# A decoder layer: the causal mask of self-attention added by VectorE instead of by a TensorE product

## The diff under test

The mask product of each head (identity times a bf16 mask, which also opened the accumulation in the bank) is taken out; the two score products of a head now write their columns themselves. VectorE, once it has the scores of a group, adds the f32 mask to the two diagonal blocks of all four heads in PSUM in one instruction (112 partitions x 896 elements, the mask repeated over the heads), waits for that to end by a semaphore, and takes the maxima as before. The bf16 copies of identity and mask go.

```diff
@@ VectorE
             def maxima(g, gp):
                 dve.wait_ge(scores_psum, g + 1)
+                diagonal = scores[0:T, :, T:3 * T]
+                nc.vector.tensor_tensor(diagonal, diagonal, mask[:].unsqueeze(1).to_broadcast([T, G, 2 * T]),
+                                        ALU.add).then_inc(masked, 1)
+                dve.wait_ge(masked, g + 1)
                 nc.vector.tensor_reduce(neg_max[gp][:, G:2 * G], scores[0:T, :, 0:2 * T], AX_X, ALU.max, negate=True)
                 nc.vector.tensor_reduce(neg_max[gp][:, 0:G], scores[0:T, :, 2 * T:3 * T], AX_X, ALU.max,
                                         negate=True).then_inc(max_ready, 1)
@@ VectorE, before the first sequence
-                    nc.vector.tensor_copy(identity_bf[:], identity[0:T, 0:T]).then_inc(consts_ready, 1)
-                    nc.vector.tensor_copy(mask_bf[:], mask[:]).then_inc(consts_ready, 1)
@@ TensorE, group_scores
-                if isinstance(g, int) and g == 0:
-                    pe.wait_ge(consts_ready, 2)
-                else:
+                if not (isinstance(g, int) and g == 0):
                     pe.wait_ge(exp_ready, g)
                 for h in range(G):
-                    mm(scores[0:T, h, T:3 * T], identity_bf[:], mask_bf[:], start=True, stop=True,
-                       skip_group_check=True)
                     q, k = stacked[c // 2][:, h, 0, c % 2, :], stacked[c // 2][:, h, 1, c % 2, :]
-                    mm(scores[0:T, h, 0:2 * T], q[:, T:2 * T], k, start=False, stop=True, skip_group_check=True)
-                    last = mm(scores[0:T, h, 2 * T:3 * T], q[:, 0:T], k[:, 0:T], start=False, stop=True,
+                    mm(scores[0:T, h, 0:2 * T], q[:, T:2 * T], k, start=True, stop=True, skip_group_check=True)
+                    last = mm(scores[0:T, h, 2 * T:3 * T], q[:, 0:T], k[:, 0:T], start=True, stop=True,
                               skip_group_check=True)
                 last.then_inc(scores_psum, 1)
```

More of the change, by code:

```diff
@@ L80, in self_attention @@
         identity, x_in, y, bn, mean_var, rstd, rs_tmp, newton = norm
-        identity_bf = sb("identity_bf", [T, T], BF16)
         mask = sb("mask", [T, 2 * T], F32)
-        mask_bf = sb("mask_bf", [T, 2 * T], BF16)
         cos = sb("cos", [128, 2 * S], F32)
@@ L126, in self_attention @@
         folded_ready = sem("folded_ready")
-        consts_ready = sem("consts_ready")
         w_hi_ready = sem("w_hi_ready")
@@ L150, in self_attention @@
         scores_psum = sem("scores_psum")
+        masked = sem("masked")
         max_ready = sem("max_ready")
```

## The program it belongs to

```python
scores = jnp.einsum('bhqd,bhkd->bhqk', q, k) / jnp.sqrt(jnp.float32(HD))
causal = jnp.tril(jnp.ones((S, S), dtype=bool))[None, None]
scores = jnp.where(causal, scores, NEG_INF)
probs = jax.nn.softmax(scores, axis=-1)
attn = jnp.einsum('bhqk,bhkd->bhqd', probs, v)
...
x = x + _L0_attn_ref(_layernorm(x, axis=-1), L0_attn_w_qkv, L0_attn_w_out)
x = x + _L0_xattn_ref(_layernorm(x, axis=-1), ctx_1024, L0_xattn_Wq, L0_xattn_Wk, L0_xattn_Wv)
x = x + _L0_ffn_ref(_layernorm(x, axis=-1), L0_ffn_w_gate, L0_ffn_w_up, L0_ffn_w_down)
```

## Where the time went without the edit

| what | value |
|---|---|
| median of the measured runs | 1461.22 us |
| the profiled execution: its own time, its span | 1462.07 us, 1460.3 us |
| TensorE (PE) busy, share of the span | 1394.7 us, 96% |
| VectorE (DVE) busy | 977.3 us, 67% |
| ScalarE (ACT) busy | 810.1 us, 55% |
| GpSimd (POOL) busy | 500.5 us, 34% |
| mean granted TensorE clock, share of full | 0.978 |

### One profiled run, no edit

The page is one execution under the profiler, slowest core; times in us unless marked ns, Lnnn a source line. Parts: engine busy times, 40 slices in busy tenths (PEclk is TensorE's granted clock), DMA queues, the critical chain, the costliest instruction groups (busy, mean ns, idle before and its releaser), DMA issues. The chain is left out here.

```text
span 1460.3 us, 30018 instructions
## 1 busy us (share of the span) xinstructions
PE 1394.7 (96%) x10322; PEld 1113.3 (76%) x10322; DVE 977.3 (67%) x1953; ACT 810.1 (55%) x2099; POOL 500.5 (34%) x802
## 2 busy tenths in 40 slices
PE   6899999999999998879999999999996999999998
PEld 5788888888888886469999999999984455555553
DVE  5455565655666554358677767776764889889895
ACT  3566666666666666344444344434431666666665
POOL 5677777777777775200000100010000111111110
PEclk9899999999999999979999999999998999999998
DMA  7666766666666667177755665566425311221111
GB/s 217 160 146 166 182 163 162 167 167 167 167 167 167 163 168 213 43 212 204 232 176 184 219 198 168 181 222 200 155 95 177 112 65 65 73 78 65 65 65 44
DMA packets 110376, 220.43 MB, mean 151 GB/s; under 512 B 12832, under 2 KB 44048, under 8 KB 110320
## 3 DMA queue, kind: packets, MB, share of 16 engines
q1 hardware_dynamic: 110320, 219.70, 52.7%
HBM read 132.61 MB, written 28.31 MB: 110 GB/s over the span
## 5 line engine op out<-in xcount | busy, mean ns | idle before, releaser
L374 ACT ACTIVATE sa_probs<-sa_scores,sa_neg_max 112x224 f32<-112x224 f32 x256 | 119.0, 465 | 122.2 <-DVE sa_neg_max L499 122.2
L289 POOL TENSOR_TENSOR sa_probs<-sa_probs,sa_rsums 112x896 f32<-112x896 f32 x64 | 107.7, 1683 | 109.2 <-DVE sa_rsums L504 109.2
L42 POOL TENSOR_TENSOR rs_tmp<-mean_var,newton 112x2 f32<-112x2 f32 x32 | 6.3, 198 | 389.9 <-DVE mean_var L1217 384.6
L508 DVE COPY sa_probs_t<-sa_turned 112x336 f32<-112x336 f32 x128 | 64.2, 502 | 109.7 <-PE sa_turned L691 109.7
L1618 ACT ACTIVATE ff_gate<-ff_gate_psum,ff_scale_gate 128x512 f32<-128x512 f32 x112 | 74.3, 688 | 102.4 <-PE ff_gate_psum L1815 94.9
L1815 PE MATMUL ff_gate_psum<-ff_gate_w,ff_y_t 128*128 128x512 bf16 x448 | 116.4, 383 | 5.6 <-DMA ff_up_w<-w_ternary 5.5
L1821 PE MATMUL ff_up_psum<-ff_up_w,ff_y_t 128*128 128x512 bf16 x448 | 115.9, 381 | 0.0
L42 POOL TENSOR_TENSOR tile_tmp<-tile_mean_var,tile_newton 128x1 f32<-128x1 f32 x28 | 5.4, 191 | 320.2 <-DVE tile_mean_var L1662 261.6
L1343 PE MATMUL ca_bank<-ca_pt_hi,ca_ctx_hi 125*128 125x224 f32 x384 | 106.3, 277 | 1.5 <-DVE ca_pt_lo L1262 1.5
L691 PE MATMUL sa_turned<-identity,sa_probs 112*112 112x112 f32 x768 | 97.8, 264 | 9.8 <-ACT sa_probs_t L383 7.0
L1840 PE MATMUL ff_down_psum<-ff_down_w,ff_h_t 128*128 128x512 bf16 x448 | 104.1, 386 | 1.5 <-ACT ff_h_t L1627 1.5
(11 more groups left out here) (184 smaller groups left out, 4378.5 us busy)
## 6 DMA issues: line engine op xcount, KB each, us to landing
sa_stacked<-sa_parts SPq DMA_DIRECT2D x512, 112.0 KB, 2.3
ca_ctx_t_raw<-in_context_t SPq DMA_DIRECT2D x32, 750.0 KB, 7.9
ca_ctx_raw<-in_context SPq DMA_DIRECT2D x32, 750.0 KB
sa_w_raw<-in_w_pieces SPq DMA_DIRECT2D x16, 768.0 KB, 5.2
ca_w_piece<-in_w_pieces SPq DMA_DIRECT2D x16, 768.0 KB, 5.0
x_in<-in_x SPq DMA_DIRECT2D x16, 448.0 KB, 4.2
sa_x_res<-in_x SPq DMA_DIRECT2D x16, 448.0 KB, 4.8
x<-sa_x_out SPq DMA_DIRECT2D x16, 448.0 KB, 5.7
```

The costliest lines, as they stand in the source:

```text
L289: nc.gpsimd.tensor_tensor(probs[gp][:, :, 0:2 * T], probs[gp][:, :, 0:2 * T], late, ALU.mult)
L374: nc.scalar.activation(probs[gp][:, h, 0:2 * T], scores[0:T, h, 0:2 * T], ACT.Exp, bias=neg_max[gp][:, G + h:G + h + 1], accum_out=sums[gp ...
L508: nc.vector.tensor_copy(probs_t[gp][:, h, :], turned[1][0:T, 0:3 * T]).then_inc(turned_dve, 1)
```

## On the chip

The changed kernel takes 1497.19 us in the median (1494.1 to 1498.6), the kernel before beside it 1461.44 us. The profiled execution took 1498.1 us, its span is 1496.3 us.

What follows compares the result with a forecast made beforehand. TensorE was taken to bound steady self-attention, with ScalarE's waits speaking against the change. Losses of 0.9, 1.1 and twice 0.2 us made about 2.4 us a sequence, 36 us over 15: 1495 us, slower, range 1477 to 1513 us.

Steps and rivals of the forecast that it cites:

- The sum: Steady self-attention: about 2.4 us lost a sequence, saved products already taken off, and 36 us over 15 steady sequences.
- The distribution: Loss by group of a sequence: 0.9 us in the first, 1.1 in the second, a net 0.2 in each other two.
- The price of the addition: One VectorE addition per group over 896 PSUM elements, between scores and maxima: 1.09 us, 1.14 us with its semaphore wait.
- The step on what the removed products are worth: TensorE's weight loads: each head's mask load holds up the next by 0.05 us; about 0.2 us a group, 14 us in all.
- the way to 1447 us: Rival: TensorE's order leaves more slack, the addition hides under VectorE's idle time, only saved products count; faster by over 0.3%: 0.07.
- ScalarE's copy, behind two heads of exponentials: Second group: TensorE waits for head 0's turned probabilities before turning head 2; nothing hides the addition, 1.1 us lost.
- the turned input of the next sequence: First group: later ScalarE delays this input and with it VectorE's start on the maxima; 0.9 us lost in that group.

## Looking back

### Why the prediction was right in its sum, and which of its terms were off

**The main cause.** The addition stands between the scores and the maxima, and everything that ScalarE does for a group stands behind the maxima. A kernel with no mask at all, neither products nor addition, took 1453.58 us, so the addition costs the changed kernel 43.6 us (1497.19 us). Into that kernel one spare VectorE addition of the same 896 elements per partition, which does not touch the scores, was put in three places, one in each kernel. Just ahead of the maxima it made it 86.5 us slower (1540.11 us), just behind them 15.9 us (1469.45 us), and later in VectorE's order, where VectorE had been idle, 10.2 us (1463.73 us). The spare instruction was longer than the real one everywhere (1.86, 1.53 and 1.49 us in the mean, against 1.09 us), so a real addition behind the maxima should cost no more than 15.9 us. So it is for the most part not VectorE's additional work, for which there is room (it is busy for 268.39 of 400 us in steady self-attention), but the late start of the exponentials. In the trace TensorE then waits for copies that ScalarE does behind these exponentials: 54.0 us of such waits of its weight loads in a window where there were 14.9 us.

**The sum was right.** The forecast was 2.4 us a sequence and 36 us in all, to 1495 us; measured were 2.39 us in the sequence that was read out and 35.75 us in all. The distribution came out too: 0.78, 1.14, 0.19 and 0.28 us more in the four groups, where 0.9, 1.1, 0.2 and 0.2 us had been forecast. The small misses have opposite signs, so the sum is closer than its terms are; some of that is luck.

**The price of the addition was right.** It was estimated at 1.09 us, by a line through two other VectorE instructions that read PSUM (0.39 us for 224 elements, 0.62 us for 448), and at 1.14 us with its own wait. (Their rounded lengths give 1.08 us, and they are a subtraction and a product, not the sums that the prediction calls them; 0.05 us for the wait had no row behind it.) The instruction took this, and the maxima began 1.11 us after it:

```profile
L497 DVE TENSOR_TENSOR sa_scores<-sa_scores,sa_mask x64: 1072/1099/1100, 41.6 to 636.2; 112x896 f32<-112x896 f32 x64
```

(The three numbers are the shortest, the median and the longest, in ns.) The Trainium skill, page "VectorE: DVE Perf Modes", section "The TRN2 errata — SBUF-src ops pay a fixed extra latency per instruction", gives (N + 151) / 0.96 ns for an f32 addition of two tensors; as an estimate by that page this is 1091 ns for N = 896. The trace agrees, with 1099 ns in the median.

**The step on what the removed products are worth was mis-sized.** The prediction said "about 0.2 us a group and 14 us in all", and gave 1447 us for a kernel that is left with the saving alone. Its own row, 0.05 us for each of 4 heads in 64 groups, makes 12.8 us. The 0.2 us a group are there in TensorE's stream of loads (a head takes 0.21 us where it took 0.26 us), but with neither product nor addition the kernel took 1453.58 us, so only 7.5 us reach the end. Group by group that is 0.08, 0.00, 0.21 and 0.18 us: in the second group of each sequence TensorE was already waiting for ScalarE's copy, and now it only waited longer, 0.49 us where it had waited 0.33 us. With the addition in place, putting the products back costs 0.2 us in each of the last two groups and nothing in the first two, and 3.8 us in all. The forecast for the change allowed for this in the second group (it was given no saving); the way to 1447 us did not.

**Which waits carry the loss is shown only in part.** The prediction named ScalarE's copy, behind two heads of exponentials, as what TensorE waits for, and in the first group also the turned input of the next sequence. The copies are the wait that the traces of the change show. A kernel with these copies moved ahead of the exponentials, and all else as in the change, still took 1489.2 us: 8.0 of 43.6 us came back. But that order brought waits of its own: ScalarE waited 169.5 us for TensorE ahead of its copies, and for the maxima only 5.2 us where it had been 161.8 us. Since the order was not measured without the addition, it neither confirms nor refutes that the copies are where the loss is made. It does show that moving them is no way out.

**A cost of VectorE's occupation was left out.** The spare addition in an idle place of VectorE's order cost 10.2 us, directly behind the maxima 15.9 us, in both cases for an instruction that was longer than the real one. How much of such a cost is in the 43.6 us was not separated.

### What to carry to other kernels

An engine that is busy throughout is not the only one whose time counts: here TensorE was busy for all of 400 us before the change, and 1.1 us on an engine with idle time to spare still cost more than the TensorE work that it replaced. Before work is moved from the busy engine to an idle one, ask where in the round it will stand; ahead of the hand-over that a third engine waits for it cost 0.68 us a group for 1.10 us, well over half its length, and behind that hand-over 0.25 us for 1.53 us. Follow one period through the timeline, engine by engine, and take at each hand-over the later of the two; where a wait is already to be seen, neither will a saving count in full nor an addition be hidden.

### What the runs showed of the hardware that was not expected

The spare addition has the size of the real one, but it reads both inputs from SBUF and writes bf16 there, where the real one has one input and its output in PSUM. Put ahead of the maxima it took between 1.08 and 2.60 us, while the real one never took more than 1.10 us. Its long executions lie where GpSimd works, and GpSimd's are stretched as well. From the timeline of the kernel with the spare addition ahead of the maxima:

```profile
303.47 2.56 DVE L498 TENSOR_TENSOR sa_spare<-sa_mask 112x896 bf16<-112x896 f32 x1
```

```profile
303.05 0.94 POOL L289 TENSOR_TENSOR sa_probs<-sa_probs,sa_rsums 112x448 f32<-112x448 f32 x1
303.94 3.10 POOL L295 TENSOR_TENSOR sa_parts<-sa_rope_sum,sa_parts 128x448 fp32r<-128x448 f32 x2
```

The two GpSimd instructions of L295 together took 3.10 us. In the kernel before, an instruction of this kind (there L296) took 1150 ns in the mean; in this kernel it took 1572 ns. In the changed kernel it took 1149 ns, so the real addition, with one input in PSUM, did not disturb GpSimd.

The Trainium skill, page "SBUF — State Buffer", section "SBUF: two separate sides", says that a VectorE instruction with two SBUF inputs and a GpSimd instruction that reads SBUF exclude each other at a shared pair of ports, each for its whole length. The stretched rows on both engines agree with that, though the runs here varied neither the operands of GpSimd nor, apart from the rest, those of VectorE.

One more number: the wait of VectorE on its own semaphore. From the start of the addition to that of the first maximum pass 1.11 us (317.02 to 318.13, with the wait), from the start of the first maximum, which runs for 1.09 us, to that of the second, which does not wait for it, 1.01 us (318.13 to 319.14). By this comparison of two different instructions, an estimate, the self-wait costs about 0.1 us a group.
